# A graph network and attention kernel: normed x goes through HBM into squares that VectorE turns, and the key and query jobs move behind the next graph's aggregation

## The chip, the cores and the metric

One core of a Trainium2 chip runs the whole program. The metric is the device time of one execution in microseconds. The engines are TensorE (PE, with its weight loads as PEld), VectorE (DVE), ScalarE (ACT), GpSimd (POOL) and SyncE (SP), which issues all the DMAs of this kernel from one queue. Each engine takes its instructions in the order in which the program wrote them, and waits on semaphores.

## The reference

There are 16 graphs of 512 nodes with 256 features, each with a 512 x 512 adjacency. A three-layer graph convolution, a residual with layer norm, an attention whose scores are multiplied by twice the adjacency, and a second residual with layer norm:

```python
def _gcn_layer(x, adj, W, b):
    support = jnp.einsum('bnf,fh->bnh', x, W)
    return jnp.einsum('bnm,bmh->bnh', adj, support) + b
x1 = relu(_gcn_layer(x, adj, W1, b1)); x1 = relu(_gcn_layer(x1, adj, W2, b2))
x = _layernorm(x + _gcn_layer(x1, adj, W3, b3))           # the "normed x", xn below
q, k, v = (proj(Wq, bq), proj(Wk, bk), proj(Wv, bv))      # 8 heads of 32
scores = jnp.einsum('bhqd,bhkd->bhqk', q, k) * SCALE * (adj + adj)
ctx = jnp.einsum('bhqk,bhkd->bhqd', softmax(scores), v)
out = _layernorm(x + ctx @ Wo.T + bo)
```

## The kernel before, in words

The kernel overlaps three graphs. While the attention of graph b runs (32 slots: 8 heads times 4 tiles of 128 query rows), the convolution of graphs b + 1 and b + 2 is done in between as *jobs*. The 32 slots are taken in 16 *pairs*, numbered 0 to 15, and every engine writes its work pair by pair. In a pair TensorE turns two earlier slots of probabilities (`turn`, L770), makes two score products (`scores`, L749), in pairs 2, 6, 10 and 14 also the context product of eight slots (`context`, L798; in pairs 2 and 6 it stands behind the jobs), in pairs 0 and 4 the output product, and then the jobs that a hand-written table names for the pair. The table is PLAN; the first two rounds, graph 0's round and the last but one have tables of their own (FIRST, SECOND, THIRD, LAST_BUT_ONE), of which THIRD takes PLAN's pairs from 3 on, and LAST_BUT_ONE its pairs below 7. An entry `(2, AX, 0, 3)` means: of graph b + 2, job AX, chunks 0 to 2.

The jobs of one graph in their order of dependence: AX and AX + 1 (aggregation of x with the adjacency, four chunks each, one for each 128-row tile of the turned adjacency), H1 (first layer's weights), S2, H2 (second layer), S3, OUT3 (third layer, row tiles), then the first layer norm gives xn in two halves, X_T (the transpose of xn on TensorE, two jobs of four 128x128 transposes), K0, Q0, K1, Q1 (keys and queries, two chunks of the turned xn each) and V. Three PSUM banks serve the jobs. A job's result leaves PSUM as two float32r parts: ACT copies the high part, DVE subtracts it from the bank for the low part (`job` in both engines; L924 and L1154). All products are done as three: high with high, high with low, low with high. Where H1 and H2 end, ACT applies relu into `hid` (which shares memory with y1), and DVE splits it into `hids` (L1128, L1130). The turned xn lies in `hids` too (`xts = hids`).

The adjacency of a later graph comes from HBM already exchanged in squares of 32 x 32 (four DMAs of 64 KB for each of four tiles, in pieces of 128 bytes), DVE turns every square in place (L1233), ACT copies the high part (L961) and POOL subtracts for the low part (L1360). TURNS and SPLITS say in which pairs: tiles 0 and 1 are split in pair 6, tile 2 in pair 8, tile 3 in pair 9. There is one copy of the split adjacency, so the splits wait until OUT3 of the graph before has ended in pair 5.

In a pair, POOL first makes the two shifts for the exponentials (L1283, each waits for DVE's masking of its slot, L1024), then in pairs 3, 7, 11 and 15 splits the context (L1328, L1330), then takes the adjacency splits, and last x_with_bias (L1299). DVE masks the two slots, then does its share of the attention, then the layer norm, the low parts of the jobs and the turns. Stacks are copies of keys and queries between partitions by DMA (L537): group 0 (K0, Q0) is needed at the first score of the next graph, group 1 in the middle of it.

The order of the SP queue in one round, below, is that of `iteration` in the sync block: the mask's last tile, the stacks of group 1, the output stores, the adjacency tiles 0 and 1, a mask tile, the stacks of group 0, x, a mask tile, the adjacency tiles 2 and 3, a mask tile.

Of the kernel before, what the change touches and what calls it, by code (L numbers as in the profile page):

```python
# [23 lines left out]
F32 = mybir.dt.float32  # L24
# [4 lines left out]
P = 128  # L29
# [10 lines left out]


PLAN = {
    0: [(1, H2 + 1, 0, 2)],
    1: [(1, H2, 2, 4)],
    2: [(1, H2 + 1, 2, 4)],
    3: [(1, S3, 0, 1), (1, S3 + 1, 0, 1), (1, S3, 1, 2), (1, S3 + 1, 1, 2)],
    4: [(1, OUT3, 0, 1), (1, OUT3 + 1, 0, 1)],
    5: [(1, OUT3 + 2, 0, 1), (1, OUT3 + 3, 0, 1)],
    7: [(1, X_T, 0, 1), (1, X_T + 1, 0, 1)],
    8: [(1, K0, 0, 1), (1, Q0, 0, 1)],  # L50
    9: [(1, K1, 0, 1), (1, Q1, 0, 1)],
    10: [(2, AX, 0, 3)],
    11: [(1, V, 0, 1), (1, V + 1, 0, 1)],
    12: [(2, AX, 3, 4), (2, AX + 1, 0, 4)],
    13: [(2, H1, 0, 1), (2, H1 + 1, 0, 1), (2, H1, 1, 2), (2, H1 + 1, 1, 2)],
    14: [(2, S2, 0, 2)],
    15: [(2, S2 + 1, 0, 2), (2, H2, 0, 2)],
}


# [44 lines left out]
FIRST_TURNS = {4: ((2, 0), (2, 1)), 7: ((2, 2),), 8: ((2, 3),)}  # L105
SECOND_TURNS = {1: ((2, 0),), 2: ((2, 1),), 3: ((2, 2),), 4: ((2, 3),), 13: ((3, 0),), 15: ((3, 1),)}
TURNS = {2: ((2, 2),), 3: ((2, 3),), 13: ((3, 0),), 15: ((3, 1),)}
FIRST_SPLITS, SPLITS = {4: (0, 1), 8: (2, 3)}, {6: (0, 1), 8: (2,), 9: (3,)}
SQUARE = 32

JOINT, LAST = ((0, 2), (2, 2), (4, 2), (6, 2)), ((0, 2), (2, 2), (4, 2), (6, 1), (7, 1))
# [33 lines left out]
def gcn_attention_kernel(nc, x, adj, W1, b1, W2, b2, W3, b3, Wq, bq, Wk, bk, Wv, bv, Wo, bo, out):  # L145
# [22 lines left out]
    with ExitStack() as ctx:  # L168
        def sb(name, shape, dt=F32):
            return ctx.enter_context(nc.sbuf_tensor(name, shape, dt))  # L170

        def sem(name):
            return ctx.enter_context(nc.semaphore(name))
# [18 lines left out]
        qk = {t: [sb(f"{t}_{k}", [P, GROUPS, N], F32R) for k in "hl"] for t in "qk"}  # L192
        stack = {t: sb(f"{t}_stack", [P, HEADS, N], F32R) for t in "qk"}

        v_use = sb("v_use", [P, NT, F])
        v_new = sb("v_new", [P, NT, P])

# [24 lines left out]
        rstd2 = sb("rstd2", [P, NT])  # L222
        minus_half = sb("minus_half", [P, 2])

        staged = probsT[:].rearrange("p k n -> p (k n)")[:, 0:7 * FC * F]\
            .rearrange("p (w c f) -> p w c f", w=7, c=FC)

# [21 lines left out]
        w_turned, w_hi, w_ready = sem("w_turned"), sem("w_hi"), sem("w_ready")  # L249
        x_loaded = sem("x_loaded")  # L250
        adj_loaded = [sem(f"adj_loaded{t}") for t in range(NT)]
        adj_turned, adj_hi, adj_ready = sem("adj_turned"), sem("adj_hi"), sem("adj_ready")
        first_adj_loaded = [sem(f"first_adj_loaded{t}") for t in range(NT)]
        mask_loaded = [sem(f"mask_loaded{t}") for t in range(NT)]
# [21 lines left out]
        def exists(graph):  # L276
            b, off = graph
            return 0 <= b + off < B
# [28 lines left out]
        def units_in(b, pair):  # L307

            plan = {-2: FIRST, -1: SECOND, 0: THIRD, B - 2: LAST_BUT_ONE}.get(b, PLAN)
            return [((b, off), j, lo, hi) for off, j, lo, hi in plan.get(pair, []) if b < B and exists((b, off))]  # L310

        def turns_in(b, pair):

            turns = {-2: {}, -1: FIRST_TURNS, 0: SECOND_TURNS}.get(b, TURNS)
            return [((b, off), t) for off, t in turns.get(pair, ()) if exists((b, off))]

        def splits_in(b, pair):

            if b < -1 or not exists((b, 2)):
                return ()  # L320
            return (FIRST_SPLITS if b < 0 else SPLITS).get(pair, ())

        def tiles_turned(graph, t):

            b, off = graph
            return NT * (b + off - 1) + t + 1
# [157 lines left out]
        def _(sp):  # L484
# [68 lines left out]
            def copy_v(b):  # L553

                if exists((b, 1)):
# [2 lines left out]
                        sp.wait_ge(pv_made, part_of[b, STEPS - 1].n + 1)  # L558
                    sp.dma_start(v_use[:, :, P:2 * P], v_new[:]).then_inc(v_ready, 16)

            def store(graph, t):
                if exists(graph):
                    b, off = graph
                    n = due(graph, NT, t + 1)
                    sp.wait_ge(out_ready, n)
                    sp.dma_start(out_v[b + off, :, t, :], y2[:, t, :]).then_inc(out_stored[t], 16)

            def iteration(b):
                if b > 0:
                    load_mask(b - 1, NT - 1)  # L570
                if b < B - 1:
                    stack_group(b - 1, 1, "k")
                    stack_group(b - 1, 1, "q")
                store((b, -1), 0)
                store((b, -1), 1)
                copy_v(b - 1)
                store((b, -1), 2)
                store((b, -1), 3)
                if b == B:
                    return  # L580
                if b >= 0:
                    load_adj(b, 0)
                    load_adj(b, 1)
                if b >= 0:
                    load_mask(b, 0)
                if b < 0:
                    first_stacks()
                else:
                    stack_group(b, 0, "k")
                    stack_group(b, 0, "q")  # L590
                load_x(b)
                if b >= 0:
                    load_mask(b, 1)
                for t in range(0 if b < 0 else 2, NT):
                    load_adj(b, t)
                if b >= 0:
                    load_mask(b, 2)
                if b == B - 2:
                    stack_group(b, 1, "k")
                    stack_group(b, 1, "q")  # L600
# [13 lines left out]
        def _(pe):  # L614
            def three(dst, lhs, rhs, chunks, lo=0, hi=None, sources=None):


                for c in range(lo, chunks if hi is None else hi):
                    if sources is not None:
                        graph, of_chunk = sources  # L620
                        if of_chunk[c] < AX and not starting(graph):
                            pe.wait_ge(adj_ready, tiles_turned(graph, of_chunk[c]))
                        else:
                            pe.wait_ge(job_done, finished(graph, of_chunk[c]))
                    for i, j in ((0, 0), (0, 1), (1, 0)):
                        last = pe.matmul(dst, lhs(i, c), rhs(j, c), start=(c == 0 and i + j == 0),  # L626
                                         stop=(c == chunks - 1 and i == 1))
                return last
# [245 lines left out]
        def _(act):  # L874
# [62 lines left out]
            def iteration(b):  # L937
                for p in pairs(b):
                    first, second = 2 * p, 2 * p + 1
                    if b == B - 1:  # L940

                        exponentials(b, first)
                        exponentials(b, second)
                        copy_turned(b, first)
                        copy_turned(b, second)
                    else:
                        exponentials(b, first)
                        copy_turned(b, first)
                        exponentials(b, second)
                        copy_turned(b, second)  # L950
                    for i in (2 * p, 2 * p + 1):
                        slots = EARLY_SPLIT_X_SLOTS if b < 0 else SPLIT_X_SLOTS
                        if i in slots:
                            split_x(b, slots.index(i))
                    for graph, j in jobs_in(b, p):
                        job(graph, j)
                    for t in splits_in(b, p):
                        act.wait_ge(adj_turned, tiles_turned((b, 2), t))

                        act.wait_ge(job_made, finished((b, 1), OUT3 + NT - 1))  # L960
                        act.activation(adjT[0][:, t, :], adj_in[:, t, :], ACT.Copy).then_inc(adj_hi, 1)  # L961
                    for layer in range(3):
                        if (b, p) == GCN_AT[layer]:
                            act.wait_ge(gcn_loaded, 16 * 3)
                            act.activation(w_gcn[0][:, layer, :, :], staged[:, layer, :, :],
                                           ACT.Copy).then_inc(gcn_hi, 1)
# [14 lines left out]
        def _(dve):  # L981
# [209 lines left out]
            def iteration(b):  # L1191

                for p in pairs(b):
# [33 lines left out]
                    for graph, j in jobs_in(b, p):  # L1227
                        if not OUT3 <= j < X_T:
                            job(graph, j)
                    for graph, t in turns_in(b, p):  # L1230

                        dve.wait_ge(adj_loaded[t], 16 * (P // SQUARE) * (graph[0] + graph[1]))
                        dve.transpose(adj_in[:, t, :], adj_in[:, t, :]).then_inc(adj_turned, 1)  # L1233
# [35 lines left out]
        def _(pool):  # L1269
# [72 lines left out]
            def iteration(b):  # L1342
                for p in pairs(b):
# [11 lines left out]
                    for graph, j in jobs_in(b, p):  # L1355
                        if j in (OUT3 + 1, OUT3 + 3):
                            rstd_1(graph, (j - OUT3) // 2)
                    for t in splits_in(b, p):
                        pool.wait_ge(adj_hi, tiles_turned((b, 2), t))
                        pool.tensor_tensor(adjT[1][:, t, :], adj_in[:, t, :],  # L1360
                                           adjT[0][:, t, :].bitcast(F32), ALU.subtract).then_inc(adj_ready, 1)
# [46 lines left out]
```

## Time and profile before

| | us |
|---|---|
| median of 3 runs | 1137.78 (1137.62 to 1139.35) |
| the profiled execution | 1138.63 |
| its span, first to last instruction | 1136.8 |
| mean granted TensorE clock | 0.997 of full |
| busy: PE, DVE, ACT, POOL | 1111.8, 909.5, 776.0, 474.4 |

The profiled execution's own time is the span and 1.8 us around it. The busy time of PE is modelled from pipelined matmuls, so that start times are the surer rows. The steady part of the program repeats with one period for each graph.

### The profile page before, as it was taken

The numbers are of one execution on the slowest core, as the hardware profiler recorded it, in microseconds if no ns is written. First come the engines' busy times: TensorE is split into PE (matmuls) and PEld (weight loads), VectorE is DVE, ScalarE is ACT, GpSimd is POOL, SyncE is SP. The second block draws the span as 40 slices with busy tenths as digits, with TensorE's granted clock in tenths as the row PEclk, the third lists the DMA queues.
The fourth block names the chain that finished last, engine by engine and source line by source line (L and its number), as shares of the span: only waits on it lengthen the run. The fifth ranks groups of instructions, "written<-read, shape, count | busy, mean of one in ns | idle before, by whom it ended". The sixth has DMA issues, their size and how long they took to land.

```text
span 1136.8 us, 29904 instructions
## 1 busy us (share of the span) xinstructions
PE 1111.8 (98%) x10641; PEld 979.0 (86%) x10641; DVE 909.5 (80%) x2361; ACT 776.0 (68%) x1760; POOL 474.4 (42%) x1034
## 2 busy tenths in 40 slices
PE   8889999999999999999999999999999999999997
PEld 7778888988889888888988989888898988889875
DVE  4668796887969788796887968789696887968897
ACT  3257676776766777677676766777667776766785
POOL 3335263452624435253352625426253352633243
PEclk9999999999999999999999999999999999999998
DMA  6496948658386783958659386683858748366670
GB/s 166 84 151 98 145 80 139 112 96 147 59 146 106 123 135 64 143 82 138 119 83 150 68 140 108 107 141 71 145 85 146 116 78 144 60 103 103 91 135 20
DMA packets 203714, 125.81 MB, mean 111 GB/s; under 512 B 133800, under 2 KB 162608, under 8 KB 203568
## 3 DMA queue, kind: packets, MB, share of 16 engines
q1 hardware_dynamic: 203568, 123.91, 65.8%
q8 instruction: 86, 1.41, 0.6%
q14 instruction: 60, 0.49, 0.2%
HBM read 44.18 MB, written 8.39 MB: 46 GB/s over the span
## 4 chain that ended last, share of the span: by engine, by line
PE 88%; DVE 6%; issue 2%; ACT 2%; POOL 1%; DMA 0%; SPq 0%; DVEq 0%; POOLq 0%; ACTq 0%
PE job L626 39%; PE turn L770 17%; PE ctx_ps L798 10%; PE score L749 9%; PE job L700 8%; PE ctx_ps L626 4%; PE ctx_ps L808 2%; DVE probs L1024 1%; ACT probs L898 1%; DVE hids_l L1154 1%; DVE ctx_full L1078 1%; DVE rinvT L1067 1%; DVE hids_l L1130 1%; DMA adj_in<-in_adj 0%; DVE hids_h L1128 0%
## 5 line engine op out<-in xcount | busy, mean ns | idle before, releaser
L898 ACT ACTIVATE probs<-probs,shift 128x512 f32<-128x512 f32 x512 | 366.0, 717 | 66.7 <-POOL shift L1283 65.8
L1024 DVE CUSTOM_DVE_ANT_0 probs<-score,mask 128x512 f32<-128x512 f32 x512 | 331.5, 684 | 69.8 <-PE score L749 69.7
L1283 POOL TENSOR_SCALAR shift<-rowmax 128x1 f32<-128x1 f32 x512 | 113.4, 225 | 452.8 <-DVE rowmax L1024 450.1
L883 ACT ACTIVATE probsT<-turn 128x512 f32<-128x512 f32 x368 | 216.2, 588 | 123.7 <-PE turn L770 123.7
L770 PE MATMUL turn<-ident,probs 128*128 128x128 f32 x1984 | 260.8, 273 | 1.9 <-ACT probs L898 0.9
L770 PEld LDWEIGHTS turn<-ident,probs 128*128 128x128 f32 x1984 | 226.7, 140 | 23.6 <-ACT probs L898 3.7
L749 PE MATMUL score<-k_stack,q_stack 128*128 128x512 f32 x496 | 175.4, 434 | 0.2
L924 ACT ACTIVATE prod_h<-job 128x512 fp32r<-128x512 f32 x96 | 57.4, 598 | 108.1 <-PE job L700 62.8
L798 PEld LDWEIGHTS ctx_ps<-probsT,v_use 128*32 128x32 f32 x4064 | 107.0, 110 | 22.7 <-issue 17.8
L798 PE MATMUL ctx_ps<-probsT,v_use 128*32 128x128 f32 x4064 | 124.2, 274 | 0.0
L1154 DVE TENSOR_TENSOR prod_l<-job,prod_h 128x512 fp32r<-128x512 f32 x96 | 66.4, 692 | 69.1 <-ACT prod_h L924 67.5
L1360 POOL TENSOR_TENSOR adjT_l<-adj_in,adjT_h 128x512 fp32r<-128x512 f32 x60 | 78.9, 1324 | 57.8 <-ACT adjT_h L961 57.8
L898 ACT ACTIVATION_READ_ACCUMULATOR probs<-probs,shift 128x1 f32 x512 | 97.7, 191 | 0.0
L1036 DVE COPY probsT<-turn 128x512 f32<-128x512 f32 x128 | 86.0, 672 | 0.4 <-PE turn L770 0.4
L700 PE MATMUL job<-w_gcn_h,hids_h 128*128 128x256 f32 x256 | 73.9, 289 | 3.5 <-DVE hids_l L1130 3.5
L749 PEld LDWEIGHTS score<-k_stack,q_stack 128*128 128x128 f32 x496 | 75.3, 191 | 1.0 <-DVE rowmax L1024 0.8
L626 PE MATMUL job<-prod_h,adjT_h 128*128 128x256 f32 x256 | 72.5, 283 | 0.8 <-DVE prod_l L1154 0.8
L626 PE MATMUL job<-prod_h,adjT_l 128*128 128x256 f32 x256 | 72.5, 283 | 0.0
L626 PE MATMUL job<-prod_l,adjT_h 128*128 128x256 f32 x256 | 72.4, 283 | 0.0
L700 PE MATMUL job<-w_gcn_l,hids_h 128*128 128x256 f32 x256 | 72.3, 282 | 0.0
L700 PE MATMUL job<-w_gcn_h,hids_l 128*128 128x256 f32 x256 | 72.2, 282 | 0.0
L1290 POOL TENSOR_TENSOR xs_l<-x_in,xs_h 128x256 fp32r<-128x256 f32 x64 | 53.1, 851 | 10.4 <-ACT xs_h L935 10.4
(142 smaller groups left out, 2509.7 us busy)
## 6 DMA issues: line engine op xcount, KB each, us to landing
mask<-in_adj SPq DMA_DIRECT2D x64, 256.0 KB, 3.4
k_stack<-k_h SPq DMA_DIRECT2D x62, 256.0 KB, 5.6
k_stack<-k_l SPq DMA_DIRECT2D x62, 256.0 KB, 8.1
adj_in<-in_adj SPq DMA_DIRECT2D x240, 64.0 KB, 2.6
q_stack<-q_h SPq DMA_DIRECT2D x60, 256.0 KB, 10.9
q_stack<-q_l SPq DMA_DIRECT2D x60, 256.0 KB, 11.9
x_in<-in_x SPq DMA_DIRECT2D x16, 512.0 KB, 8.1
out<-y SPq DMA_DIRECT2D x64, 128.0 KB, 3.0
```

The costliest lines, as they stand in the source:

```text
L626: last = pe.matmul(dst, lhs(i, c), rhs(j, c), start=(c == 0 and i + j == 0), stop=(c == chunks - 1 and i == 1))
L700: last = pe.matmul(bank[:, t * F:(t + 1) * F], hids[i][:, c, n * P:(n + 1) * P], w_gcn[m][:, layer, c, :], start=(c == 0 and t == 0 and i ...
L749: pe.matmul(score_ps[i % 2][:], stack_of(graph, g, "q")[:, h, t * P:(t + 1) * P], stack_of(graph, g, "k")[:, h, :], start=True, stop=True) ...
L770: last = pe.transpose(turn_bank(g, k)[:, c * P:(c + 1) * P], probs[:, ring, c * P:(c + 1) * P], ident[:])
L798: pe.matmul(bank[DH * h:DH * (h + 1), k * P:(k + 1) * P], v_use[:, c, col:col + DH], turned_slot[:, c * P:(c + 1) * P], start=(c == 0), st ...
L883: act.activation(probsT[:, turned_place(g, k), :], turn_bank(g, k)[:], ACT.Copy).then_inc(copied_act, 1)
L898: act.activation(ring, ring, ACT.Exp, bias=shift[:, k % 8:k % 8 + 1], scale=SCORE_SCALE, accum_out=rowsum[:, step // 2 % 2, column:column ...
L1024: dve.tensor_tensor_reduce(probs[:, soft(b, i), :], score_ps[i % 2][:], mask[:, t, :], 1.0, float(np.finfo(np.float32).min), ALU.mult, ALU ...
L1036: dve.tensor_copy(probsT[:, turned_place(g, k), :], turn_bank(g, k)[:]).then_inc(copied_dve, 1)
L1154: dve.tensor_tensor(lo, bank, hi.bitcast(F32), ALU.subtract).then_inc(job_done, 1)
L1283: pool.tensor_scalar(shift[:, h:h + 1], rowmax[:, h:h + 1], -SCORE_SCALE, None, ALU.mult).then_inc(shift_ready, 1)
L1360: pool.tensor_tensor(adjT[1][:, t, :], adj_in[:, t, :], adjT[0][:, t, :].bitcast(F32), ALU.subtract).then_inc(adj_ready, 1)
```

## The change

For graphs 1 to 14 the two X_T jobs on TensorE are gone. SP stores the normed x (each half as soon as it is there) into an HBM tensor `xn_rows`, waits until both halves have landed, and loads it again as exchanged 32 x 32 squares in eight DMAs of 64 KB into `xq`, which is the memory of `hid`. In pair 9 DVE turns the squares in place, one instruction for each of two chunks, ACT copies the high part into `hids[0]`, and POOL subtracts for the low part; the K0 job waits for POOL. Graphs 0 and 15 keep the transposes on TensorE. PLAN is rearranged: the aggregation AX of the next but one graph moves from pairs 10 and 12 to pairs 7 to 9, keys, queries and values from pairs 8, 9 and 11 to pairs 10 to 13, H1 to 13 and 14, S2 to 15, and H2 to pairs 0 and 1. Adjacency tiles 2 and 3 are split one pair earlier, in 7 and 8.

```diff
 PLAN = {
-    0: [(1, H2 + 1, 0, 2)],
-    1: [(1, H2, 2, 4)],
-    2: [(1, H2 + 1, 2, 4)],
+    0: [(1, H2, 0, 2), (1, H2 + 1, 0, 2)],
+    1: [(1, H2, 2, 4), (1, H2 + 1, 2, 4)],
     3: [(1, S3, 0, 1), (1, S3 + 1, 0, 1), (1, S3, 1, 2), (1, S3 + 1, 1, 2)],
     4: [(1, OUT3, 0, 1), (1, OUT3 + 1, 0, 1)],
     5: [(1, OUT3 + 2, 0, 1), (1, OUT3 + 3, 0, 1)],
-    7: [(1, X_T, 0, 1), (1, X_T + 1, 0, 1)],
-    8: [(1, K0, 0, 1), (1, Q0, 0, 1)],
-    9: [(1, K1, 0, 1), (1, Q1, 0, 1)],
-    10: [(2, AX, 0, 3)],
-    11: [(1, V, 0, 1), (1, V + 1, 0, 1)],
-    12: [(2, AX, 3, 4), (2, AX + 1, 0, 4)],
-    13: [(2, H1, 0, 1), (2, H1 + 1, 0, 1), (2, H1, 1, 2), (2, H1 + 1, 1, 2)],
-    14: [(2, S2, 0, 2)],
-    15: [(2, S2 + 1, 0, 2), (2, H2, 0, 2)],
+    7: [(2, AX, 0, 2)],
+    8: [(2, AX, 2, 3), (2, AX + 1, 0, 2)],
+    9: [(2, AX, 3, 4), (2, AX + 1, 2, 4)],
+    10: [(1, K0, 0, 1)],
+    11: [(1, Q0, 0, 1), (1, K1, 0, 1)],
+    12: [(1, Q1, 0, 1), (1, V, 0, 1)],
+    13: [(1, V + 1, 0, 1), (2, H1, 0, 1), (2, H1 + 1, 0, 1)],
+    14: [(2, H1, 1, 2), (2, H1 + 1, 1, 2)],
+    15: [(2, S2, 0, 1), (2, S2 + 1, 0, 1), (2, S2, 1, 2), (2, S2 + 1, 1, 2)],
 }
-FIRST_SPLITS, SPLITS = {4: (0, 1), 8: (2, 3)}, {6: (0, 1), 8: (2,), 9: (3,)}
+FIRST_SPLITS, SPLITS = {4: (0, 1), 8: (2, 3)}, {6: (0, 1), 7: (2,), 8: (3,)}
+
+XT_TURN_AT = 9
+        xq = hid
+        xn_rows = nc.dram_tensor("xn_rows", [N, F], F32).ap()
...
+            def exchange_x(graph):
+
+                n = graph[0] + graph[1]
+                if not squared(graph):
+                    return
+                if n > 1:
+                    sp.wait_ge(xq_loaded, 16 * (P // SQUARE) * FC * (n - 1))
+                rows = xn_rows.rearrange("(t p) f -> p t f", p=P)
+                for half in range(2):
+                    tiles = slice(2 * half, 2 * half + 2)
+                    sp.wait_ge(xn_ready, due(graph, NT, 2 * half + 2))
+                    sp.dma_start(rows[:, tiles, :], xn[:, tiles, :]).then_inc(xn_stored, 16)
+                sp.wait_ge(xn_stored, 16 * 2 * n)
+                squares = xn_rows.rearrange("(s r) (c a i) -> c a r s i", r=SQUARE, a=P // SQUARE, i=SQUARE)
+                for c in range(FC):
+                    for a in range(P // SQUARE):
+                        sp.dma_start(xq[SQUARE * a:SQUARE * (a + 1), c, :].rearrange("r (s i) -> r s i", i=SQUARE),
+                                     squares[c, a]).then_inc(xq_loaded, 16)
...
                 if b >= 0:
+                    exchange_x((b, 1))
                     load_adj(b, 0)
                     load_adj(b, 1)
...
+                        elif X_T <= of_chunk[c] < K0 and squared(graph):
+                            pe.wait_ge(xt_ready, squares_turned(graph, c))
...
                     for graph, j in jobs_in(b, p):
                         job(graph, j)
+                    if p == XT_TURN_AT and b >= 0 and squared((b, 1)):
+                        for c in range(FC):
+                            act.wait_ge(xt_turned, squares_turned((b, 1), c))
+                            act.activation(hids[0][:, c, :], xq[:, c, :], ACT.Copy).then_inc(xt_hi, 1)
...
                     for graph, j in jobs_in(b, p):
                         if not OUT3 <= j < X_T:
                             job(graph, j)
+                    if p == XT_TURN_AT and b >= 0 and squared((b, 1)):
+                        dve.wait_ge(xq_loaded, 16 * (P // SQUARE) * FC * (b + 1))
+                        for c in range(FC):
+                            dve.transpose(xq[:, c, :], xq[:, c, :]).then_inc(xt_turned, 1)
...
+                    if p == XT_TURN_AT and b >= 0 and squared((b, 1)):
+                        for c in range(FC):
+                            pool.wait_ge(xt_hi, squares_turned((b, 1), c))
+                            pool.tensor_tensor(hids[1][:, c, :], xq[:, c, :], hids[0][:, c, :].bitcast(F32),
+                                               ALU.subtract).then_inc(xt_ready, 1)
```

## Rows read from the trace of the kernel before

**Rows 1.** The page: busy time, and the chain that ended last.

```profile
PE 1111.8 (98%) x10641; PEld 979.0 (86%) x10641; DVE 909.5 (80%) x2361; ACT 776.0 (68%) x1760; POOL 474.4 (42%) x1034
...
PE 88%; DVE 6%; issue 2%; ACT 2%; POOL 1%; DMA 0%; SPq 0%; DVEq 0%; POOLq 0%; ACTq 0%
```

**Rows 2.** Timeline of PE: start us, us, instruction; pairs 7 and 8.

```profile
508.69 1.04 PE L716 MATMUL job<-ident,xn 128*128 128x128 f32 x8
509.57 1.24 PE L770 MATMUL turn<-ident,probs 128*128 128x128 f32 x8
510.56 0.71 PE L749 MATMUL score<-k_stack,q_stack 128*128 128x512 f32 x2
511.51 0.47 PE L626 MATMUL job<-hids_h,w_qkv_h 128*128 128x512 f32 x1 [0.23 <-DVE hids_l L1154]
```

**Rows 3.** Windows, one a pair (6, 7, 8, 9, 10, 12): busy, clock, DMA share.

```profile
503.77:507.35 3.58, 3.58 (x78) 3.03 (x77) 3.58 (x13) 1.93 (x5) 1.74 (x4) 1.00 0.22 73
507.35:509.57 2.22, 2.22 (x21) 2.08 (x20) 2.03 (x7) 2.02 (x6) 1.84 (x3) 1.00 0.03 7
509.57:514.36 4.79, 4.54 (x25) 3.36 (x24) 4.63 (x12) 4.13 (x9) 3.14 (x8) 1.00 0.57 90
...
514.36:518.42 4.06, 4.06 (x23) 3.45 (x22) 2.96 (x8) 3.86 (x9) 2.37 (x4) 1.00 0.17 29
518.42:524.10 5.68, 5.68 (x86) 4.68 (x85) 3.22 (x7) 4.12 (x10) 3.04 (x5) 1.00 1.05 176
...
528.30:533.06 4.76, 4.76 (x28) 4.02 (x27) 3.26 (x8) 1.20 (x2) 1.60 (x4) 1.00 1.08 139
```

**Rows 4.** Timeline of POOL, pairs 6 to 9, and one row seven graphs later.

```profile
507.90 0.31 POOL L1283 TENSOR_SCALAR shift<-rowmax 128x1 f32<-128x1 f32 x1 [0.38 <-DVE rowmax L1024]
508.17 2.68 POOL L1360 TENSOR_TENSOR adjT_l<-adj_in,adjT_h 128x512 fp32r<-128x512 f32 x2
...
511.63 0.74 POOL L1330 TENSOR_TENSOR ctxT_l<-ctx_full,ctxT_h 128x256 fp32r<-128x256 f32 x1
...
987.64 2.68 POOL L1360 TENSOR_TENSOR adjT_l<-adj_in,adjT_h 128x512 fp32r<-128x512 f32 x2
```

**Rows 5.** Timeline of DVE, pair 6.

```profile
503.75 0.74 DVE L1162 TENSOR_TENSOR y<-job,xb 128x256 f32<-128x256 f32 x2
...
507.12 0.69 DVE L1024 CUSTOM_DVE_ANT_0 probs<-score,mask 128x512 f32<-128x512 f32 x1
...
507.73 0.73 DVE L1188 TENSOR_SCALAR xn<-y,mv,rstd 128x256 f32<-128x256 f32 x2
```

**Rows 6.** Groups by line and form: count, busy us, mean ns.

```profile
L716 PE MATMUL job<-ident,xn 128*128 128x128 f32 x128 | 17.1, 273 | 0.7 <-DVE xn L1188 0.7
...
L1233 DVE STREAM_TRANSPOSE adj_in<-adj_in 128x512 f32<-128x512 f32 x60 | 42.0, 701 | 0.0
...
L961 ACT ACTIVATE adjT_h<-adj_in 128x512 fp32r<-128x512 f32 x60 | 35.9, 623 | 13.5 <-DVE adj_in L1233 13.5
```

**Rows 7.** Timeline of DVE: AX + 1's low half; H1's two.

```profile
533.88 0.69 DVE L1154 TENSOR_TENSOR prod_l<-job,prod_h 128x512 fp32r<-128x512 f32 x1 [2.04 <-ACT prod_h L924]
...
537.82 0.69 DVE L1130 TENSOR_TENSOR hids_l<-y,hids_h 128x512 fp32r<-128x512 f32 x1
...
538.88 0.69 DVE L1130 TENSOR_TENSOR hids_l<-y,hids_h 128x512 fp32r<-128x512 f32 x1
```

**Rows 8.** SP's issues in the timeline; DMA issues: KB, us to landing.

```profile
509.64 4.06 SPq L510 DMA_DIRECT2D adj_in<-in_adj  x8
...
530.55 10.16 SPq L510 DMA_DIRECT2D adj_in<-in_adj  x8
...
mask<-in_adj SPq DMA_DIRECT2D x64, 256.0 KB, 3.4
...
adj_in<-in_adj SPq DMA_DIRECT2D x240, 64.0 KB, 2.6
...
q_stack<-q_l SPq DMA_DIRECT2D x60, 256.0 KB, 11.9
```

More of the change, by code:

```diff
@@ L251, in gcn_attention_kernel @@
         adj_loaded = [sem(f"adj_loaded{t}") for t in range(NT)]
+        xn_stored, xq_loaded = sem("xn_stored"), sem("xq_loaded")
+        xt_turned, xt_hi, xt_ready = sem("xt_turned"), sem("xt_hi"), sem("xt_ready")
         adj_turned, adj_hi, adj_ready = sem("adj_turned"), sem("adj_hi"), sem("adj_ready")
@@ L310, in units_in, with squared, squares_turned @@
             return [((b, off), j, lo, hi) for off, j, lo, hi in plan.get(pair, []) if b < B and exists((b, off))]
+        def squared(graph):
+            return 0 < graph[0] + graph[1] < B - 1
+        def squares_turned(graph, c):
+            return FC * (graph[0] + graph[1] - 1) + c + 1
         def turns_in(b, pair):
```

## The prediction

> **What bounds the kernel now.** I read the page first. TensorE is busy for 1111.8 of 1136.8 us, and the chain that ended last lies on it for 88% [rows 1]. So what matters is TensorE's order of work: an instruction taken out of it is a gain only if nothing behind it then has to wait, and every wait put into it is a loss at full price. The granted clock is 1.00 in every stretch of [rows 3], so nothing below is priced by the clock.
>
> Then I laid TensorE's timeline over one pair after another of one graph in steady state (one period is 68.5 us: the same POOL row stands at 508.17 and, seven graphs later, at 987.64 [rows 4]). A pair begins with turning two slots of probabilities (T) and two score products (S). T and S take 1.34 us together: the pair that starts at 507.35 reaches its first job at 508.69 [rows 2, 3]. What follows T and S in a pair is listed in PLAN. The reader is to see two things there. First, pair 7 holds nothing but T, S and the eight transposes of xn, which take 0.88 us (508.69 to 509.57), and pair 8 then pays for it: the turned x must pass ACT and DVE before K0 can start, so K0 starts at 511.51, 0.95 us after the first score, and the trace names DVE's hids_l as what it waited for [rows 2]. Pair 8 (K0, Q0) takes 4.79 us, pair 9 (K1, Q1; the same amount of matmul) 4.06 us [rows 3]. Second, the splits of the next adjacency on POOL lie just here: two tiles from 508.17 to 510.85 [rows 4]. In the kernel before nobody needs them until pair 10.
>
> **What is removed.** Fourteen graphs lose their X_T jobs: 14 x 0.88 us on TensorE (by the groups, 14 x 8 x 17.1/128 us = 15.0 us, a little more, because the ends are modelled [rows 6]). The wait of pair 8 goes too: 4.79 - 4.06 = 0.73 us. Together 1.61 us per graph, 22.5 us in all. Were nothing to wait behind, that would be the gain.
>
> **Step A: the aggregation in pair 7.** PLAN now puts (2, AX, 0, 2) where X_T stood. Chunk 0 needs adjacency tile 0, chunk 1 needs tile 1, both from POOL. SPLITS leaves these two in pair 6. They can't start earlier than now: POOL takes them after the two shifts of pair 6, the second shift (507.90) waits for DVE's second masking of that pair (507.12), and DVE is late there because it first does the first layer norm of this graph, which starts when OUT3 ends [rows 4, 5]. None of that is changed, and pair 6 remains as it is. Tile 0 is ready at 508.17 + 1.34 = 509.51, tile 1 at 510.85 [rows 4]; TensorE wants them at 508.69 and 0.68 us later. One chunk (three matmuls) is 0.68 us: the five chunks of pair 12 are 4.76 - 1.34 us [rows 3]. So chunk 1 ends at 510.85 + 0.68 + 0.1 (my estimate for the semaphore and the restart; the matmul after the wait of [rows 2] is drawn out to 0.47) = 511.63 in place of 508.69 + 1.37 = 510.06. Cost 1.57 us. Below this lies 1.4 us (no restart), above 1.9 us (the larger restart at both waits).
>
> **Step B: the third tile in pair 8.** SPLITS moves tile 2 from pair 8 to pair 7. On POOL the two shifts and the two parts of split_context stand ahead of it, until 511.63 + 0.74 = 512.37 [rows 4]; with 1.34 us more tile 2 is ready at 513.7. TensorE, late by step A, reaches this chunk at 511.63 + 1.34 = 512.97. Cost 0.75 us; nothing if POOL were a little earlier, 1.2 us if the shifts slip as well. Tile 3 comes after pair 8's shifts, about 515.8; pair 8 ends at about 515.8 and pair 9 wants the tile at 517.1, so it is covered.
>
> **Step C: the first keys in pair 10.** On DVE the two transposes of the squares stand behind pair 9's jobs, that is behind the low half of AX + 1, whose last matmul ends pair 9. Call that end E. In pair 12 before, where AX + 1 ended at 533.06, DVE's prod_l started at 533.88, E + 0.82 [rows 3, 7]; DVE's 128x512 instructions follow each other by 0.61 us [rows 5]. So the transposes run from E + 1.43 (0.70 us each), ACT's copy of the first (0.62 us) ends at E + 2.8, and POOL's two subtractions (1.34 us each, half of the row of tiles 0 and 1) end at E + 4.15 and E + 5.5 [rows 4, 6]. TensorE does T, S and a context in pair 10 before K0: 5.68 less three chunks, E + 3.63 [rows 3]. K0 ends at E + 5.5 + 0.68 + 0.1 = E + 6.3 in place of E + 5.0. Cost 1.3 us; 0.6 us if POOL's second subtraction overlaps better, 2 us if POOL holds the shifts or its x_with_bias (0.75 us) ahead. ACT loses two evictions and gains two copies, DVE loses two subtractions and gains two transposes of the same size: no net cost there.
>
> **Steps that I cost at nothing, and their cover.** *The exchange.* On SP the new stores stand behind the output stores and ahead of the adjacency loads. xn's second half is ready at 508.46 [rows 5]; a store of 256 KB by the row of the mask lands after 3.4 us, at 512; eight loads of 64 KB in 128-byte pieces are issued in 4.06 us and land 2.6 us after issue as eight of adj_in do now [rows 8], so at 516 to 518.6. DVE asks for them at E + 1.43 = 520.7 with E = 519.24 (515.83, plus 1.34, plus three chunks). Two us and more of cover. The next adjacency tiles are issued about 6 us later, and are turned in pairs 13 and 15 only. *The stacks.* K0 ends at E + 6.3 = 525.5, Q0 2.7 us later; with 1.5 us on ACT and DVE each (as AX + 1 above) and some queueing there, the stacks of group 0 are issued from 527 to about 533. The last takes 11.9 us [rows 8] and lands by 545. Pairs 11 to 15 take 4.1, 4.1, 4.1, 5.0 and 4.2 us by their contents, so the next graph's first score is at about 548. Thin, but covered. *S2 moved to pair 15.* It loses the context that stood between H1 and it. H1's low half is ready 1.39 us after the end of pair 13 now (537.82 + 0.69 against 537.12, which is pair 12's end plus the 4.06 us of a pair with pair 9's amount of matmul), H1 + 1's at 2.45 us [rows 3, 7]; in pair 15, S2 starts after 1.34 us and takes chunk 1 after 2.8 us. At most 0.1 us per graph. *H2 and H2 + 1 together in pairs 0 and 1*: both ready long before S3, since pair 2 (T, S, context: 3.58 us as pair 6 [rows 3]) lies between. Nothing.
>
> The Trainium skill ("DMA: Bandwidth & Descriptors", Specifications) says that transfers under 512 bytes fall short of line rate because the DMA engine reads, modifies and writes. The case's trace shows 512 KB in 128-byte pieces issued in 4.06 us on an otherwise empty queue, and in 10.16 us on a full one [rows 8]; by the rule the exchange would be among the slow transfers, which is the third rival below.
>
> **The sum.** -1.61 + 1.57 + 0.75 + 1.3 = +2.0 us per graph, +0.1 for S2: 2.1 us, times 14 graphs = +29 us. Against the profiled execution (1138.63 us: the span of 1136.8 and 1.8 around it, 0.85 above the median of the runs) that is 1168; against the median 1137.78 it is 1167. I take 1167. With the low bounds of A, B and C (1.4, 0.2, 0.6) it is +0.6 us per graph, 1146; with the upper ones (1.9, 1.2, 2) +3.5, 1187; all at one end is unlikely, so the forecast's own range is 1150 to 1182.
>
> **Rivals.** *1. Splits in time (the other side).* Place: POOL in pair 6. If tiles 0 and 1 came 1.5 us earlier than in [rows 4], A and B would vanish, and -1.61 + 1.3 = -0.3 us per graph remain: 1133.5. It decides where tile 1 is done before 509.4. For it: the reordered pairs 0 to 2 could leave DVE less behind. Against: DVE's lateness in pair 6 begins with OUT3's end, and the splits keep their place from graph to graph (508.17 and seven equal periods later [rows 4]). Chance 0.10; that nothing at all waits (1115) 0.04. *2. No wait for K0.* If the transposes were done before AX + 1's low half, only A and B remain: +0.7 us, 1148. Against it stands the order in the code. 0.09. *3. Late squares.* If the eight loads took 10.16 us to issue, as on the full queue, they would land at 512 + 10.2 + 2.6 = 524.8; DVE, with all maskings queued behind, waits 4 us: +6 us per graph, about 1220. Against: the DMA share in pair 6 is 0.22 and nothing else is issued there [rows 3]. 0.07. *4. Gain and waits cancel*, 1138: 0.04. The forecast itself has 0.66.
>
> **How the numbers follow.** No change that this kernel's measurement can tell is 0.2%, 2.3 us. Slower: forecast, rivals 2 and 3, 0.82, less 0.02 for their low edges. Faster: rival 1, 0.14, less 0.01 at its edge. The rest is the same. The range reaches down to 1140, above rival 1 and the cancelled case, and up to 1186, short of the late squares.
>
> **What would show it.** After: no L716 matmuls but for two graphs; idle time of TensorE before AX's matmul put down to POOL adjT_l (about 14 x 1.4 us, and 14 x 0.7), and before the K0 matmul put down to POOL's new subtraction (14 x 1.1); pair 7 of 4.3 us, pair 8 of 4.2, pair 10 of 6.3, pair 9 of 3.4; none before scores. The prediction is wrong if POOL's adjT_l starts before 0.5 us into pair 7, if K0 starts without idle time, or if DVE waits for a DMA ahead of the transposes.

## The result and the profile after

The changed kernel takes 1174.97 us (median of 4 runs, 1174.02 to 1176.44) against 1137.70 for the kernel before in the same session: a ratio of 1.0325, with a 95% interval of 1.0313 to 1.0337. It is 37.3 us slower; 1167 was forecast, with a range to 1186. The profiled execution took 1175.8 us, its span is 1174.0 us.

The page after, the two rows that answer to [rows 1]:

```profile
PE 1115.7 (95%) x10529; PEld 961.9 (82%) x10529; DVE 901.7 (77%) x2361; ACT 783.5 (67%) x1760; POOL 498.6 (42%) x1062
...
PE 70%; DVE 11%; POOL 10%; issue 5%; ACT 3%; DMA 0%; DVEq 0%; SPq 0%; POOLq 0%; ACTq 0%
```

The 112 transposes are gone (10641 matmuls are now 10529), and yet TensorE shows no less busy time. Pair 7, in the windows below, is recorded busy for 3.25 us with 2.71 us of work in it (T, S and two chunks): around a wait the records of the matmuls are longer and overlap less. So the row that tells more is the chain. Before it lay 88% on TensorE and 1% on POOL; now 70% and 10%. TensorE's idle time is 1174.0 - 1115.7 = 58 us, where it was 25. No share of the chain is a DMA's.

The waits after, TensorE's rows (who waited for whom; us in total, times, longest):

```profile
PEld job L664 <- issue: 46.3, 46, 1.7
...
PE job L664 <- POOL adjT_l L1411: 26.5, 44, 1.5
...
PE job L664 <- POOL hids_l L1407: 10.8, 28, 0.6
...
PEld job L738 <- DVE hids_l L1172: 9.3, 17, 1.3
```

The last row is met again under step D. TensorE waits for POOL's adjacency 44 times, which fits three waits in each of 14 rounds and two more, and for the low half of the turned squares twice in each of 14. The first row is for the most part the weight loads of the same matmuls, which the profile puts to issue.

Where they lie is seen in TensorE's timeline of one round, which answers to [rows 2] (start us, us, instruction, idle before):

```profile
526.94 0.47 PE L664 MATMUL job<-adjT_h,xs_h 128*128 128x512 f32 x1 [0.90 <-POOL adjT_l L1411]
...
528.10 0.50 PE L664 MATMUL job<-adjT_h,xs_h 128*128 128x512 f32 x1 [0.23 <-POOL adjT_l L1411]
...
530.96 0.47 PE L664 MATMUL job<-adjT_h,xs_h 128*128 128x512 f32 x1 [0.54 <-POOL adjT_l L1411]
...
540.79 0.47 PE L664 MATMUL job<-hids_h,w_qkv_h 128*128 128x512 f32 x1 [0.56 <-POOL hids_l L1407]
```

The first three are steps A and B of the prediction (tiles 0, 1 and 2), the last is the first of the two waits of step C. POOL's splits of tiles 0 and 1 (together) and of tile 2, in its timeline:

```profile
525.37 2.68 POOL L1411 TENSOR_TENSOR adjT_l<-adj_in,adjT_h 128x512 fp32r<-128x512 f32 x2
...
529.52 1.29 POOL L1411 TENSOR_TENSOR adjT_l<-adj_in,adjT_h 128x512 fp32r<-128x512 f32 x1
```

The windows of the same round, pairs 7 to 10 (busy of PE, PEld, DVE, ACT, POOL; clock, DMA share, GB/s), answer to [rows 3]:

```profile
524.54:528.91 4.37, 3.25 (x18) 2.19 (x17) 3.19 (x10) 3.65 (x9) 3.90 (x8) 1.00 0.28 94
528.91:533.09 4.18, 3.64 (x21) 2.82 (x19) 1.98 (x5) 2.81 (x8) 3.59 (x6) 1.00 0.77 122
533.09:536.48 3.39, 3.39 (x21) 2.90 (x20) 2.05 (x7) 2.27 (x5) 1.08 (x3) 1.00 0.80 124
536.48:542.73 6.25, 5.48 (x83) 4.06 (x82) 3.97 (x9) 3.71 (x8) 3.37 (x5) 1.00 0.30 64
```

Pairs 7 and 8 show POOL busy for nearly their whole length and TensorE not: in this order TensorE goes at POOL's pace there. In pair 10 no engine is full, the mark of a chain that runs from engine to engine.

So that all rounds count, I took the start of the first turn of every pair from TensorE's timeline and the medians over 13 rounds, in us:

| pair | 2 | 3 | 4 | 5 | 6 | 7 | 8 | 9 | 10 | 11 | 12 | 13 | 14 | 15 | 0 | 1 | round |
|---|---|---|---|---|---|---|---|---|---|---|---|---|---|---|---|---|---|
| before | 4.95 | 4.20 | 5.65 | 4.21 | 3.58 | 2.21 | 4.79 | 4.07 | 5.66 | 4.20 | 4.76 | 4.07 | 5.02 | 4.16 | 4.16 | 2.72 | 68.41 |
| after | 3.59 | 4.20 | 5.65 | 4.20 | 3.58 | 4.37 | 4.19 | 3.39 | 6.26 | 4.08 | 4.14 | 4.16 | 4.98 | 4.48 | 5.61 | 4.07 | 70.95 |

A round is 2.54 us longer; 14 of them make 35.6 of the 37.3 us. The rest lies in single pairs of a few rounds, each 0.4 to 0.9 us longer than its median.

### The profile page after: what moved, and what is told of

Read it like the earlier page. It is cut to its first block, busy times and chain, and to the rows that moved or that the text cites. A ratio compares the mean times of both kernels' runs of the same rounds, so it can differ in the third digit from the quotient of the medians.

```text
span 1174.0 us, 29861 instructions
## 1 busy us (share of the span) xinstructions
PE 1115.7 (95%) x10529; PEld 961.9 (82%) x10529; DVE 901.7 (77%) x2361; ACT 783.5 (67%) x1760; POOL 498.6 (42%) x1062
## 4 chain that ended last, share of the span: by engine, by line
PE 70%; DVE 11%; POOL 10%; issue 5%; ACT 3%; DMA 0%; DVEq 0%; SPq 0%; POOLq 0%; ACTq 0%
PE job L664 33%; PE turn L808 13%; PE job L738 8%; PE score L787 7%; PE ctx_ps L836 5%; POOL adjT_l L1411 4%; PE ctx_ps L664 4%; POOL hids_l L1407 3%; DVE probs L1066 2%; DVE stats L1212 2%; DVE y L1158 1%; DVE y L1204 1%; POOL ctxT_l L1376 1%; PE ctx_ps L846 1%; ACT prod_h L962 1%
## 5 line engine op out<-in xcount | busy, mean ns | idle before, releaser
L1329 POOL TENSOR_SCALAR shift<-rowmax 128x1 f32<-128x1 f32 x512 | 109.8, 219 | 474.4 <-DVE rowmax L1066 473.2
L948 ACT ACTIVATE y<-job,b_cols 128x512 f32<-128x512 f32 x64 | 44.0, 688 | 57.5 <-PE job L664 57.5
L664 PE MATMUL job<-adjT_h,xs_h 128*128 128x512 f32 x128 | 54.1, 423 | 26.5 <-POOL adjT_l L1411 26.5
```

The costliest lines, as they stand in the source:

```text
L1329: pool.tensor_scalar(shift[:, h:h + 1], rowmax[:, h:h + 1], -SCORE_SCALE, None, ALU.mult).then_inc(shift_ready, 1)
```

## The experiments

The theory: the loss is the sum of waits of TensorE that the new order makes, A and B for POOL's split of the adjacency, C for the squares that DVE turns behind pair 9's low halves, and a small one, D, for H1's low half in pair 15. Rivals: the traffic of the exchange costs; the exchange costs and the order is free; POOL has too little time whatever the order; the squares come late. All ratios are against the kernel before, run on the same chip in the same session.

**Turn first.**

```diff
+                    if p == XT_TURN_AT and b >= 0 and squared((b, 1)):
+                        ...
+                            dve.transpose(xq[:, c, :], xq[:, c, :]).then_inc(xt_turned, 1)
                     for graph, j in jobs_in(b, p):
                         if not OUT3 <= j < X_T:
                             job(graph, j)
-                    if p == XT_TURN_AT and b >= 0 and squared((b, 1)):
-                        ...
```

> DVE turns the squares ahead of pair 9's low halves instead of behind them; all else as in the changed kernel. Theory of the waits (K0 waits because the turn stands behind the last low half): pair 10 falls from 6.26 us to about 5.0, the other pairs stay, 14 x 1.2 = 17 us less than 1175, so about 1158. Rival of the late squares: they are not there when DVE asks 1.5 us earlier, DVE waits for the DMA and the time stays at 1175 or rises.

1157.50 us, ratio 1.0171 (1.0154 to 1.0188). Pair 10 is 4.98 us, every other pair as after: C is 1.28 us per graph, and DVE waits for no DMA. POOL's two subtractions now start 1.9 us after it became free, in place of 3.4, and TensorE no longer waits for them:

```profile
529.66 2.54 POOL L1407 TENSOR_TENSOR hids_l<-y,hids_h 128x512 fp32r<-128x512 f32 x2 [1.91 <-ACT hids_h L998]
```

(POOL's timeline of this kernel.) The changed kernel has the same stretch, DVE, ACT and POOL in its full timeline, so:

```profile
537.31 0.69 DVE L1196 TENSOR_TENSOR prod_l<-job,prod_h 128x512 fp32r<-128x512 f32 x1 [0.56 <-ACT prod_h L962]
537.91 1.29 DVE L1275 STREAM_TRANSPOSE y<-y 128x512 f32<-128x512 f32 x2
538.65 1.22 ACT L998 ACTIVATE hids_h<-y 128x512 fp32r<-128x512 f32 x2 [1.37 <-DVE y L1275]
539.36 2.52 POOL L1407 TENSOR_TENSOR hids_l<-y,hids_h 128x512 fp32r<-128x512 f32 x2 [3.37 <-ACT hids_h L998]
```

The transposes stand right behind the low half, for which DVE had waited 0.56 us; this is the order that the prediction read from the diff.

**The aggregation later.**

```diff
-    7: [(2, AX, 0, 2)],
-    8: [(2, AX, 2, 3), (2, AX + 1, 0, 2)],
-    9: [(2, AX, 3, 4), (2, AX + 1, 2, 4)],
+    8: [(2, AX, 0, 2), (2, AX + 1, 0, 2)],
+    9: [(2, AX, 2, 3), (2, AX + 1, 2, 3), (2, AX, 3, 4), (2, AX + 1, 3, 4)],
```

> Pair 7 is left without a job; pair 8 takes chunks 0 and 1 of AX and AX + 1, pair 9 chunks 2 and 3 of both. Theory of the waits: TensorE comes to each adjacency tile after POOL has made it; pair 7 takes what the softmax loop needs (about 2.2 us, as with the transposes before), pairs 8 and 9 take 4.1 each, 10.4 us in place of 11.94; 14 x 1.5 = 21 us less, about 1154. Rival (POOL is simply too slow for this stretch, whatever the order): the waits move to pairs 8 and 9 and the time stays within 5 us of 1175.

1155.58 us, ratio 1.0154 (1.0139 to 1.0169). The waits for the adjacency are gone in the steady rounds, and pairs 7, 8 and 9 take 1.65 + 4.88 + 4.07 = 10.60 us in place of 11.95: 1.35 us per graph, A and B together less what the score loop now takes. Its price shows in pair 8, and not in pair 7 where I had put it: the turn waits there for ACT's copy (TensorE's timeline of this kernel):

```profile
517.75 0.63 PE L807 MATMUL turn<-ident,probs 128*128 128x128 f32 x4 [0.56 <-ACT probsT L920]
```

So POOL does have the time, and the order decides.

**No exchange on the DMA queues.**

```diff
-                    exchange_x((b, 1))
...
-                        dve.wait_ge(xq_loaded, 16 * (P // SQUARE) * FC * (b + 1))
+                        dve.wait_ge(xn_ready, due((b, 1), NT, NT))
```

> Leaves out the stores and loads of the normed x: DVE turns what lies in y1, so the attention is computed from other numbers; every wait and instruction on the compute engines stays. Theory of the waits: no change, 1172 to 1176. Rival (the added DMA traffic, 1 MB a graph in small pieces, delays other transfers or the engines): faster by more than 1%, below 1163.

1174.86 us, ratio 1.0324 (1.0309 to 1.0340): no difference from the changed kernel's 1174.97. Its page counts 203713 DMA packets where that of the changed kernel has 270467. A quarter of the packets is gone, and pair by pair the medians are those of after within 0.02 us. In the order of the changed kernel the traffic costs nothing; the last experiment shows where this ends.

**The new order alone.**

```diff
-            return 0 < graph[0] + graph[1] < B - 1
+            return False
...
-    9: [(2, AX, 3, 4), (2, AX + 1, 2, 4)],
+    9: [(2, AX, 3, 4), (2, AX + 1, 2, 4), (1, X_T, 0, 1), (1, X_T + 1, 0, 1)],
```

> The new order of the jobs alone: the normed x is turned on TensorE again (both X_T jobs at the end of pair 9), no exchange. Theory of the waits: the waits for the adjacency in pairs 7 and 8 stay, the wait for K0 (1.27 us) goes and the transposes (0.88 us) come back: 0.4 us per graph less, about 1169. Rival (the exchange and its splits are what costs, the order is free): back to about 1138 or below 1145.

1168.08 us, ratio 1.0265 (1.0250 to 1.0281). Pairs 7 and 8 keep their 4.37 and 4.20, pair 9 rises by 0.90 for the transposes, pair 10 falls to 4.98. The new order without the exchange costs 30 us, and the exchange as it stands another 7: what it takes off TensorE it gives back at once in C.

**The context of pair 14 behind the jobs.**

```diff
-CONTEXT_LAST = (2, 6)
+CONTEXT_LAST = (2, 6, 14)
```

> Only the context of pair 14 moves behind the pair's jobs, so that it lies between H1 and S2 again, as before the change. Theory: the 0.3 us by which pair 15 is longer than its contents (4.48 for 4.2) are S2's wait for H1's low half; pair 15 falls to 4.2, 14 x 0.28 = 4 us less than 1175, about 1171. Rival (pair 15 is long for another reason, such as the score loop): no change, 1174 to 1176.

1169.61 us, ratio 1.0284 (1.0270 to 1.0298). Pair 15 is 4.20, and pair 0 falls too, from 5.61 to 5.52: D is 0.37 us per graph. How the second part comes about is told under step D below.

**All three together.** Turn first, the aggregation in pairs 8 and 9, and the context behind the jobs; no other edit.

> Turn ahead of the low halves, the aggregation in pairs 8 and 9, and the context of pair 14 behind its jobs, together. Theory: the three waits add up, one period is 70.95 - 1.28 - 1.32 - 0.28 = 68.1 us against 68.41 before, 14 x 0.3 = 4 us less than before: about 1133. Rival (the waits hide each other, and one that was covered comes out): one period above 68.4, 1138 or more.

1133.13 us (5 runs), ratio 0.9961 (0.9949 to 0.9974): 0.4% faster than before, and the slowest of the five, 1134.58, lies below every run of the kernel before (1137.58 and more). The round is 67.94 us; the three gains, 1.28 + 1.35 + 0.37 from 70.95, would make 67.95. The waits add up.

**One chunk in pair 7.**

```diff
+    7: [(2, AX, 0, 1)],
-    8: [(2, AX, 0, 2), (2, AX + 1, 0, 2)],
+    8: [(2, AX, 1, 2), (2, AX + 1, 0, 2)],
```

> As the three together, but pair 7 takes the first chunk of AX, so that its wait for tile 0 and pair 8's wait for the exponentials and copies (0.8 us) run at the same time. Theory: pairs 7 and 8 take 2.95 + 3.4 in place of 1.65 + 4.88, pair 9 4.1: 0.2 us per graph less than the three together, about 1130. Rival (both waits have POOL's order as their cause and just change places): the same as the three together, within 1 us.

1134.24 us, ratio 0.9967 (0.9955 to 0.9980), the round 68.02 us: no gain over the three together. The expectation missed: pair 8 fell to 3.42 as expected, pair 7 is 3.18 and not 2.95. The wait for tile 0 is still 0.89 us and merely stands where the wait for ACT stood.

**Tile 0 between the shifts.** As the last one, and on POOL:

```diff
+                    early = (0,) if p == 6 and 0 in splits_in(b, p) else ()
                     for i in (2 * p, 2 * p + 1):
                         shifts(b, i)
+                        if i == 2 * p:
+                            for t in early:
+                                split_adj(b, t)
...
                     for t in splits_in(b, p):
+                        if t not in early:
+                            split_adj(b, t)
```

> As with one chunk in pair 7, and POOL makes tile 0 between the two shifts of pair 6 in place of behind both. Theory: tile 0 is ready 0.65 us earlier and the second shift only 0.9 us later, of which ACT feels 0.3; pair 7 falls from 2.95 to 2.1, pair 8 rises by 0.5: 0.2 us per graph less than with one chunk, about 1127. Rival (the late shift holds the exponentials and so pair 8's turns by as much as is won): the same as with one chunk or 5 us worse.

1130.40 us (1129.28 to 1131.52), ratio 0.9935 (0.9921 to 0.9949): the fastest here, 0.65% under the kernel before and 3.8% under the changed one. Pair 7 is 2.34 and pair 8 is 3.78, the round 67.53 us. The step from one chunk is 3.8 us, where 0.2 us per graph, 2.8 in all, was expected; the 1127 itself was missed because the version that it started from had not come down to 1130. In a round of median length (pair 7 from 503.79) TensorE is idle for less than 0.1 us before AX's matmuls, and for 0.17 us until ACT's copy. What comes next is seen on DVE, and in one of the rounds on TensorE:

```profile
718.40 1.31 DVE L1272 STREAM_TRANSPOSE y<-y 128x512 f32<-128x512 f32 x2 [2.55 <-DMA y<-xn_rows]
...
721.28 0.47 PE L664 MATMUL job<-hids_h,w_qkv_h 128*128 128x512 f32 x1 [0.68 <-POOL hids_l L1416]
```

With the stretch shortened, DVE now waits for the squares in all 14 rounds, 16.1 us together and up to 2.6. The median of pair 10 is still 4.99, but in the six rounds in which DVE waited 1.3 us or more the pair takes 5.14 to 6.39, some 3 us together. These are the late squares of the prediction: their cover is used up, and the exchange, which cost nothing in the order of the changed kernel, begins to cost.

## Why the prediction came out as it did

Its mechanism held for the removed work and for A, B and C, each within 0.1 us; its sum was 8 us short of the median measured, and nearly half of that lies in D, whose mechanism it had only in part. By its steps:

- *Removed work*, 1.61 us per graph: as forecast, within 0.04. Without the transposes and the wait behind them the round would be 68.41 - 1.61 = 66.8. The four waits as measured below (1.66, 0.80, 1.28 and 0.37) taken off 70.95 leave 66.84, so that no cost of the other moves shows. The experiment with the new order alone put the transposes at 0.90 us. The fastest version has 67.53.
- *Step A*: 4.28 us forecast for pair 7, 4.37 measured; less the 2.71 us of its work that is a wait of 1.66 in place of 1.57. POOL's split starts 0.83 us into the pair, as before (525.37 against 524.54), and both tiles are done at 528.05. TensorE then ends the pair at 528.91, 0.86 us later, where I gave 0.78 (a chunk and 0.1 for the restart): the restart was mis-sized. With one chunk in pair 7 the pair ends on tile 0 instead. There that tile took 1.42 us and not half of 2.68 (507.03 to 508.45), and the pair ended 0.93 us behind it; the two make the 0.23 us by which that expectation was short.
- *Step B*: a wait of 0.75 us forecast, 0.80 measured (4.19 for the pair, less T, S and three chunks, which pair 9 does in 3.39 without a wait); tile 2 starts on POOL at 529.52, right behind split_context.
- *Step C*: pair 10 forecast at 6.3, measured at 6.26; undoing it gave back 1.28 us for the 1.3 forecast.
- *Step D*, which I put at "at most 0.1 us": 0.37. This term was mis-sized, and it is the largest miss in the steps. H1's low half is ready 1.38 us after the start of pair 15 (560.10), as forecast, but S2's first matmul then starts at 561.63 where T and S would have let it start at 561.44, and the next one follows 0.19 us behind it where the others keep 0.12. I had priced such a restart in A and C and left it out here; pair 15 is 0.28 us longer by it. The other 0.09 us lie in pair 0, which the step did not look at: DVE's masks of pair 15 stand behind H1's four instructions, the context stands behind the masks, POOL splits it after that, and the output product of pair 0 waits for this split. With the context of pair 14 behind the jobs neither wait is left.

The rows of D after, from the timelines of DVE and of the weight loads:

```profile
560.79 0.69 DVE L1172 TENSOR_TENSOR hids_l<-y,hids_h 128x512 fp32r<-128x512 f32 x1
...
561.60 0.19 PEld L738 LDWEIGHTS job<-w_gcn_h,hids_h 128*128 128x128 f32 x1 [0.43 <-DVE hids_l L1172]
...
565.90 0.18 PEld L664 LDWEIGHTS ctx_ps<-w_o_h,ctxT_h 128*128 128x128 f32 x1 [0.25 <-POOL ctxT_l L1376]
```

- *Covers*: in the changed kernel the exchange, the stacks and H2 with H2 + 1 cost nothing, as forecast. The second store was issued behind xn's second half, SP waited 1.9 us for its landing (26.1 us in 14 rounds), and the loads took 4.05 us to issue, where 4.06 was read from [rows 8]. Pair 3 is 4.20 as before.

SP's timeline after, for the exchange and the loads of the adjacency tiles 2 and 3:

```profile
523.27 2.80 SPq L588 DMA_DIRECT2D xn_rows<-xn  x2
527.84 4.05 SPq L593 DMA_DIRECT2D y<-xn_rows  x8
...
551.25 16.19 SPq L526 DMA_DIRECT2D adj_in<-in_adj  x8
```

The last row took 10.16 us in [rows 8]. Now the stacks are issued right ahead of it (544.43 to 549.89); that they make it longer was not tested. These tiles are turned in pairs 2 and 3 of the next round, which are 3.59 and 4.20 as their contents ask, so this too is covered.

So +2.54 was measured for a sum of +2.11, and the 0.43 us between them are D with 0.27, A with 0.09, B with 0.05 and the removed work with 0.04, less 0.02 in C. Over 14 rounds this makes 6 us; the last 2 us are the single long pairs, for which I had no term. Of the five longest, two are pair 7, where TensorE waited 1.35 us for tile 0 in place of 0.90; in the other three (pairs 4, 15 and 0) the idle time has no releaser but "issue". What causes those stays open. They exist before as well (pair 4 took 5.92 and 6.26 us in two rounds), and no run here was aimed at them.

*The rivals.* Splits in time: fell, POOL's split starts 0.83 us into pair 7 (525.37 against 524.54), as before. No wait for K0: fell. Late squares: fell for this kernel, where the loads are issued by 531.89 and DVE turns them from 537.91; in the fastest version they come, and TensorE pays for them in six rounds of 14. The Trainium skill's sentence on transfers under 512 bytes ("DMA: Bandwidth & Descriptors", Specifications) bears on that one. In the windows after, pair 7, in which the stores' packets of 1 KB carry nearly all the bytes, moves 94 GB/s at a DMA share of 0.28, and pairs 8 and 9, with 128-byte packets alone, move 122 to 124 GB/s at 0.77 to 0.80: less than half for the same busy time. So far the trace agrees with the page; the reason that it gives is not seen in these rows. The length of the pieces is not all, as pair 10 of [rows 3], in which the stacks are copied in pieces of 2 KB, has 176 GB/s at 1.05. For the changed kernel it didn't matter, since the experiment without the exchange took the same time. Gain and waits cancel: fell.

## What to carry to other kernels

Work taken off the bounding engine is worth what it took only if what is put in its place has its inputs by then: look up, for every job that moves earlier, when its producer is done now, on which engine, and behind what. Here two places in another engine's program order (the turn behind a low half, the split behind two shifts), three lines of a table and the place of one context on TensorE made the difference between 3.3% slower and 0.65% faster, with the same instructions. A cover of some instructions between producer and consumer, once moved, has to be priced again for both engines, and for those who queue behind the producer. So has the cover of a transfer when the order around it gets shorter: the squares had some to spare in the slow order and none in the fast one.

## What the runs showed of the hardware

- A dependent matmul starts 0.15 us after the recorded end of POOL's split when it waits for a single tile (530.81 to 530.96), and 0.05 us after it for the second of two (528.05 to 528.10). It is then drawn out to 0.47 or 0.50 us where its neighbours take 0.40.
- Moving 0.5 MB out and in again for each graph, the loads in 128-byte pieces, did not show in the time of the changed kernel: 1174.97 with it and 1174.86 without. In the fastest version the same loads are late for DVE in every round.
- Busy time of TensorE rose by 4 us while 112 matmuls were taken away. Its busy share is no measure of the work left; the idle time before a job and its releaser are.
